# Attention scores from float32r operands of two parts, two heads in the two halves of the array, in a decoder layer with a routed feed-forward

### What is the reference?

```python
q = rope(heads(x @ W_q.T + b_q)); k = rope(heads(x @ W_k.T + b_k)); v = heads(x @ W_v.T + b_v)
scores = einsum('bhtd,bhsd->bhts', q, k)
probs  = softmax((scores + causal_mask) / sqrt(8), axis=-1)
x = layernorm(x + (probs @ v) @ W_o.T + b_o)
# feed-forward: softmax gate over 8 experts, top 2 by score + bias,
# each routed row scaled by its score: silu(r @ w1[e]) * (r @ w3[e]) @ w2[e], summed by token
x = layernorm(x + ffn(x))
```

### What does the change do?

q and k are split into two float32r parts (12 bits each, held in 4 bytes) in place of three bf16 parts (2 bytes). The contraction has 4 products of 8 channels (32 rows) and one row of zeros or shift: 33 rows for a max task, 35 for a score. Even heads stand at partitions 0 to 34 and odd heads at 64 to 98, so that two heads lie in different halves of the array's rows. Tasks now alternate between even and odd heads, and in a quad two scores are followed by two max tasks. The mask matmuls stay bf16 with 128 rows, and the one of each product stays right behind it. GpSimd and ScalarE do one rounding and one subtraction of each piece where they did two of each. The shift of a step is six transfers in place of three, and the reload of its queries six in place of four.

```diff
-PARTS = 3
+PARTS = 2
+HP = H // 2
+PG = G // 2
+SIDE = 64
 TERMS = PARTS * PARTS * C
-SHIFT = TERMS
-ROWS = 96
+ROWS_MAX = TERMS + 1
+SHIFT = ROWS_MAX
+ROWS = SHIFT + PARTS
...
-    return n, r // BPT % G, r % BPT, r // (BPT * G)
+    return n, 2 * (r // (2 * BPT) % PG) + r % 2, r // 2 % BPT, r // QT_TASKS
...
-        KA = sb("KA", [P, H, T], BF16)
-        QA = sb("QA", [P, H, QT], BF16)
+        KA = sb("KA", [P, HP, T], F32R)
+        QA = sb("QA", [P, HP, QT], F32R)
...
+            def load_keys(ps, ts, loaded):
+                for s in range(2):
+                    for b in range(2):
+                        at = s * SIDE + b * R
+                        sp.dma_start(KW[at:at + R, ps, ts], k_rows[s, :, ps, ts]).then_inc(loaded, 16)
+
+            def load_queries(ps, ts, loaded):
+                for s in range(2):
+                    at = s * SIDE
+                    sp.dma_start(QW[at:at + R, ps, :], q_rows[s, :, ps, ts]).then_inc(loaded, 16)
+                    sp.dma_start(QW[at + R:at + R + C, ps, :], q_rows[s, C:R, ps, ts]).then_inc(loaded, 16)
+                    sp.dma_start(QW[at + R + C:at + 2 * R, ps, :], q_rows[s, 0:C, ps, ts]).then_inc(loaded, 16)
...
-                for j in range(PARTS):
-                    sp.dma_start(QA[SHIFT + j:SHIFT + j + 1, bass.ts(g, G), :].rearrange("o h (b p) -> o (h b) p", p=P),
-                                 mT[j * G * BPT:(j + 1) * G * BPT, n % 2, :]).then_inc(q_shifted[g], 16)
+                for s in range(2):
+                    for j in range(PARTS):
+                        at, m = s * SIDE + SHIFT + j, (s * PARTS + j) * PG * BPT
+                        sp.dma_start(QW[at:at + 1, bass.ts(g, PG), :].rearrange("o h (b p) -> o (h b) p", p=P),
+                                     mT[m:m + PG * BPT, n % 2, :]).then_inc(q_shifted[g], 16)
...
-                last = M.matmul(dst[:, 0:w], QA[0:ROWS, h, bb * P:(bb + 1) * P], KA[0:ROWS, h, c * QT:c * QT + w], start=True, stop=True)
+                at = h % 2 * SIDE
+                last = M.matmul(dst[:, 0:w], QA[at:at + ROWS_MAX, h // 2, bb * P:(bb + 1) * P], KA[at:at + ROWS_MAX, h // 2, c * QT:c * QT + w], start=True, stop=True)
                 if diag:
                     last = M.matmul(dst[:, w - P:w], identb[:], mask_qk[:], start=False, stop=True, skip_group_check=True)
...
-                last = M.matmul(dst[:, q0:QT], KA[0:ROWS, h, bass.ts(kb, P)], QA[0:ROWS, h, q0:QT], start=True, stop=True)
+                at = h % 2 * SIDE
+                last = M.matmul(dst[:, q0:QT], KA[at:at + ROWS, h // 2, bass.ts(kb, P)], QA[at:at + ROWS, h // 2, q0:QT], start=True, stop=True)
                 if kb >= i * BPT:
                     last = M.matmul(dst[:, q0:q0 + P], identb[:], mask_kq[:], start=False, stop=True, skip_group_check=True)
...
-                    for hh in range(G):
+                    for hh in range(0, G, 2):
                         scores(t, hh)
-                        for k in ahead[hh:hh + 1]:
+                        scores(t, hh + 1)
+                        for k in ahead[hh:hh + 2]:
                             max_task(k)
```

More of the change, by code:

```diff
@@ L25 @@
 BF16 = mybir.dt.bfloat16
+F32R = mybir.dt.float32r
 I32 = mybir.dt.int32
@@ L43 @@
 SCALE = 1.0 / float(np.sqrt(np.float32(C)))
-PARTS = 3
+PARTS = 2
+HP = H // 2
+PG = G // 2
+SIDE = 64
 TERMS = PARTS * PARTS * C
-SHIFT = TERMS
-ROWS = 96
+ROWS_MAX = TERMS + 1
+SHIFT = ROWS_MAX
+ROWS = SHIFT + PARTS
+QT_TASKS = G * BPT
 MASKED = -1e30
@@ L125, in task, with max_column @@
     r = k - FIRST_TASK[n]
-    return n, r // BPT % G, r % BPT, r // (BPT * G)
+    return n, 2 * (r // (2 * BPT) % PG) + r % 2, r // 2 % BPT, r // QT_TASKS
+def max_column(hh, bb):
+    return (hh % 2) * PG * BPT + (hh // 2) * BPT + bb
 MAX_QUAD = [-1 if FIRST_TASK[n + 1] <= AHEAD else min(t for t in range(QUADS) if tasks_done(t) >= FIRST_TASK[n + 1]) for n in range(STEPS)]
@@ L198, in sem @@
             return ctx.enter_context(nc.semaphore(name))
-        q_dram = nc.dram_tensor("q_parts", [PARTS, C, H, T], BF16, kind="Internal").ap()
-        k_dram = nc.dram_tensor("k_parts", [PARTS, C, H, T], BF16, kind="Internal").ap()
+        q_dram = nc.dram_tensor("q_parts", [PARTS, C, H, T], F32, kind="Internal").ap()
+        k_dram = nc.dram_tensor("k_parts", [PARTS, C, H, T], F32, kind="Internal").ap()
         xs_dram = nc.dram_tensor("routed_rows", [XS_ROWS, W], F32, kind="Internal").ap()
@@ L236, in build @@
         e_bias = sb("e_bias", [P, E])
-        KA = sb("KA", [P, H, T], BF16)
-        QA = sb("QA", [P, H, QT], BF16)
-        pad_k = sb("pad_k", [ROWS - SHIFT, QT], BF16)
-        pad_q = sb("pad_q", [ROWS - SHIFT, QT], BF16)
+        KA = sb("KA", [P, HP, T], F32R)
+        QA = sb("QA", [P, HP, QT], F32R)
+        pads = sb("pads", [1 + PARTS, QT])
         vaug = sb("vaug", [P, BLOCKS, H, C + 1])
@@ L248, in build @@
         mpart = sb("mpart", [P, 4, TILES, G * BPT])
-        negm = sb("negm", [P, 2, 2, G * BPT])
-        msplit = sb("msplit", [P, 2, PARTS, G * BPT], BF16)
-        mT = sb("mT", [PARTS * G * BPT, 2, P], BF16)
+        negm = sb("negm", [P, 2, G * BPT])
+        msplit = sb("msplit", [P, 2, 2, PARTS, PG * BPT])
+        mT = sb("mT", [PARTS * G * BPT, 2, P])
         z2 = sb("z2", [P, 2, BPT, D])
@@ L291, in build @@
         rope = pro[:, 3 * T + 4 * QT:3 * T + 6 * QT].rearrange("p (a t) -> p a t", a=2)
-        rest = pro[:, 3 * T + 6 * QT:3 * T + 8 * QT].rearrange("p (a t) -> p a t", a=2)
-        parts = pro[:, 3 * T + 8 * QT:3 * T + 14 * QT].bitcast(BF16).rearrange("p (s a i t) -> p s a i t", s=2, a=2, i=PARTS)
+        parts = pro[:, 3 * T + 6 * QT:3 * T + 14 * QT].rearrange("p (s a i t) -> p s a i t", s=2, a=2, i=PARTS)
         def carve(mem):
@@ L385, in _ @@
             sp.dma_start(e_bias[:], bcast(a["L0_ffn_expert_bias"], 0, P)).then_inc(bias_loaded, 16)
-            rows = dict(q=q_dram.rearrange("j c h t -> (j c) h t"), k=k_dram.rearrange("j c h t -> (j c) h t"))
+            q_rows = q_dram.rearrange("j c (p s) t -> s (j c) p t", s=2)
+            k_rows = k_dram.rearrange("j c (p s) t -> s (j c) p t", s=2)
             R = PARTS * C
-            sp.wait_ge(pool_const, 3)
-            sp.dma_start(QA[SHIFT:ROWS], bcast(pad_q[:], 1, H)).then_inc(k_loaded[0], 16)
+            KW, QW = KA[:, :, :].bitcast(F32), QA[:, :, :].bitcast(F32)
+            def load_keys(ps, ts, loaded):
[9 more added lines that the diff above has]
+                    sp.dma_start(QW[at + R + C:at + 2 * R, ps, :], q_rows[s, 0:C, ps, ts]).then_inc(loaded, 16)
+            sp.wait_ge(pool_const, 2)
+            for s in range(2):
+                at = s * SIDE + TERMS
+                sp.dma_start(QW[at:at + 1], bcast(pads[0:1], 1, HP)).then_inc(k_loaded[0], 16)
             for i in range(TILES):
-                sp.dma_start(KA[SHIFT:ROWS, :, bass.ts(i, QT)], bcast(pad_k[:], 1, H)).then_inc(k_loaded[i], 16)
+                for s in range(2):
+                    at = s * SIDE + TERMS
+                    sp.dma_start(KW[at:at + 1 + PARTS, :, bass.ts(i, QT)], bcast(pads[:], 1, HP)).then_inc(k_loaded[i], 16)
             for i in range(TILES):
@@ L395, in _ @@
                 sp.wait_ge(parts_stored[i], 32)
[L397 to L405, removed]
+                halves = [(bass.ts(0, HP // 2), k_loaded[0]), (bass.ts(1, HP // 2), late_heads_loaded)] if i == 0 else [(bass.ts(0, HP), k_loaded[i])]
+                for ps, loaded in halves:
+                    load_keys(ps, ts, loaded)
+                    if i == 0:
+                        load_queries(ps, ts, loaded)
             def load_expert(e):
@@ L435, in _ @@
                     g, i = n % GROUPS, n // GROUPS + 1
-                    hs = bass.ts(g, G)
                     sp.wait_ge(st_ready, G * FIRST_QUAD[n + 1])
-                    for b in range(PARTS):
-                        sp.dma_start(QA[b * R:(b + 1) * R, hs, :], rows["q"][:, hs, bass.ts(i, QT)]).then_inc(q_loaded[g], 16)
-                    sp.dma_start(QA[SHIFT:SHIFT + PARTS, hs, :], QA[ROWS - PARTS:ROWS, hs, :]).then_inc(q_loaded[g], 16)
+                    load_queries(bass.ts(g, PG), bass.ts(i, QT), q_loaded[g])
             sp.wait_ge(pad_first_ready, 1)
@@ L487, in link @@
                 pool.wait_ge(pool_step, steps[0])
-            link(nc.gpsimd.memset(pad_k[:], 0.0))
-            nc.gpsimd.memset(pad_k[0:PARTS], 1.0).then_inc(pool_const, 1)
-            nc.gpsimd.memset(pad_q[:], 0.0).then_inc(pool_const, 1)
+            link(nc.gpsimd.memset(pads[:], 1.0))
+            nc.gpsimd.memset(pads[0:1], 0.0).then_inc(pool_const, 1)
             nc.gpsimd.memset(vaug[:, :, :, C:C + 1], 1.0).then_inc(pool_const, 1)
-            pool.wait_ge(pool_const, 3)
+            pool.wait_ge(pool_const, 2)
             link(nc.gpsimd.memset(padrow[:], 0.0))
@@ L507, in _ @@
                 for j in range(2):
[L509 to L515, removed]
+                    pool.wait_ge(rounded, 2 * i + j + 1)
```

(43 more changed lines are left out.)

### Where does the old version spend its time?

The page is one execution under the profiler, slowest core; times in us unless marked ns, Lnnn a source line. Parts: engine busy times, 40 slices in busy tenths (PEclk is TensorE's granted clock), DMA queues, the critical chain, the costliest instruction groups (busy, mean ns, idle before and its releaser), DMA issues.

```text
span 736.2 us, 11940 instructions
## 1 busy us (share of the span) xinstructions
PE 601.1 (82%) x3929; PEld 271.4 (37%) x3930; DVE 470.9 (64%) x1056; ACT 384.3 (52%) x894; POOL 150.3 (20%) x251
## 2 busy tenths in 40 slices
PE   4646069999999999999999998999997149999950
PEld 2423034444434334333333342333322126666630
DVE  1767049988898978898988887888301603333325
ACT  1230035665656656667677665776796214444423
POOL 2353100001025010060000000600000234444435
PEclk9685559999999999999999998999999559999995
DMA  6779810111012101020100000000000021111123
GB/s 168 166 158 211 111 21 19 37 47 48 20 30 76 48 1 48 1 74 5 47 1 19 1 2 1 30 2 0 3 0 1 20 67 51 53 44 50 48 71 122
DMA packets 40546, 35.38 MB, mean 48 GB/s; under 512 B 5502, under 2 KB 39048, under 8 KB 40236
## 3 DMA queue, kind: packets, MB, share of 16 engines
q1 hardware_dynamic: 33256, 23.93, 14.8%
q10 hardware_dynamic: 4932, 5.98, 2.8%
q0 software_dynamic: 2304, 4.79, 1.8%
HBM read 22.31 MB, written 10.06 MB: 44 GB/s over the span
## 4 chain that ended last, share of the span: by engine, by line
PE 62%; DVE 13%; issue 9%; DMA 9%; POOL 2%; SPq 2%; ACT 1%; ACTq 0%; DVEq 0%; POOLq 0%
PE bank L1121 14%; PE scoresT L1106 12%; PE bank L1045 9%; DVE mpart L808 7%; PE scoresT L1045 5%; PE bank L1185 5%; DMA k_parts<-pro 4%; PE scoresT L1199 4%; PE scoresT L1206 3%; DMA xres<-in_L_attn_x 3%; DMA QA<-mT 1%; PE scoresT L1108 1%; PE bank L1175 1%; PE bank L1047 1%; POOL routed_rows L549 1%
## 5 line engine op out<-in xcount | busy, mean ns | idle before, releaser
L660 ACT ACTIVATE probs<-scoresT 128x512 f32<-128x512 f32 (+3 forms) x640 | 298.9, 542 | 153.4 <-PE scoresT L1108 79.7
L808 DVE TENSOR_REDUCE mpart<-bank 128x1 f32<-128x512 f32 (+3 forms) x417 | 241.8, 608 | 35.8 <-PE bank L1047 22.2
L1106 PE MATMUL scoresT<-QA,KA 96*128 96x512 bf16 (+3 forms) x640 | 216.8, 354 | 27.2 <-DMA QA<-mT 26.4
L808 DVE TENSOR_REDUCE mpart<-scoresT 128x1 f32<-128x512 f32 (+2 forms) x223 | 131.9, 597 | 46.3 <-PE scoresT L1047 40.8
L1045 PE MATMUL bank<-KA,QA 96*128 96x512 bf16 (+3 forms) x417 | 148.8, 360 | 14.9 <-DMA QA<-q_parts 10.0
L1121 PE MATMUL bank<-probs,vaug 128*9 128x512 f32 (+3 forms) x1280 | 148.4, 536 | 0.1
L1106 PEld LDWEIGHTS scoresT<-QA,KA 96*128 96x128 bf16 x640 | 62.3, 99 | 122.7 <-ACT probs L660 58.7
L1045 PE MATMUL scoresT<-KA,QA 96*128 96x512 bf16 (+2 forms) x223 | 79.8, 364 | 5.8 <-DVE mpart L808 5.5
L1045 PEld LDWEIGHTS bank<-KA,QA 96*128 96x128 bf16 x417 | 41.5, 100 | 78.0 <-DVE mpart L808 50.2
L527 POOL CAST msplit<-negm 128x16 bf16<-128x16 f32 x16 | 3.1, 197 | 303.7 <-DVE negm L815 303.7
L1108 PE MATMUL scoresT<-mask_kq,identb 128*128 128x128 bf16 x256 | 55.9, 223 | 0.0
(11 more groups left out here) (153 smaller groups left out, 546.0 us busy)
## 6 DMA issues: line engine op xcount, KB each, us to landing
QA<-q_parts SPq DMA_DIRECT2D x36, 96.0 KB
pro<-in_L_ffn_w SPq DMA_DIRECT2D x16, 176.0 KB
probs<-routed_rows SPq DMA_DIRECT2D x40, 66.0 KB, 1.9
pro<-const_cos_sin ACTq DMA_DIRECT2D x2, 1024.0 KB
pro<-expert_rows SPq DMA_DIRECT2D x4, 512.0 KB, 5.6
KA<-pad_k SPq DMA_DIRECT2D x4, 384.0 KB
q_parts<-pro ACTq DMA_DIRECT2D x4, 384.0 KB, 9.4
k_parts<-pro ACTq DMA_DIRECT2D x4, 384.0 KB, 13.5
```

The source lines that it names most:

```text
L660: nc.scalar.activation(probs[:, t % 2, hh, q0:QT], st[:, st_bank(m), q0:QT], ACT.Exp, scale=SCALE).then_inc(exp_done, 1)
L808: V.tensor_reduce(mpart[:, n % 4, c, hh * BPT + bb:hh * BPT + bb + 1], max_bank(k)[:, 0:w], X, ALU.max).then_inc(max_read, 1)
L1106: last = M.matmul(dst[:, q0:QT], KA[0:ROWS, h, bass.ts(kb, P)], QA[0:ROWS, h, q0:QT], start=True, stop=True)
```

### How fast was the old version?

| what | value |
|---|---|
| median of the runs | 739.83 us |
| span of the profiled execution | 736.2 us |
| TensorE busy | 601.1 us (82%) |
| VectorE busy | 470.9 us (64%) |
| ScalarE busy | 384.3 us (52%) |
| GpSimd busy | 150.3 us (20%) |
| DMA | 40546 packets, 35.38 MB |

### What happened to the run time?

Run time went up by 53.3%.

The changed kernel takes 1129.39 us (median of four runs, 1123.91 to 1140.38) against 742.81 us for the kernel before (median of four, 735.85 to 746.22). It is slower by 387 us: the two medians give a ratio of 1.520, and the estimate on record is 1.533, 95% interval 1.523 to 1.543.

The account below looks back on a forecast made before the run. The prediction took TensorE and VectorE as nearly level in the loop of quads, VectorE limiting the gain. It summed 739.8 - 15 - 5 + 38 = 758 us and predicted 757 us, 8 times in 10 between 712 and 798.

Parts of the forecast that it names:

- Two heads at once cost half, 82 us less: Off-diagonal products, 384 scores and 384 tasks: two heads running at once cost half, taking 82 us off TensorE.
- Of that VectorE lets through perhaps 15 us: Loop of quads: VectorE, nearly level with TensorE, lets perhaps 15 us of the 82 us saved on TensorE through.
- Each change between a half and the whole costs 0.1 us: Diagonal masks of 128 rows: each change of the array's division costs 0.1 us, eight per quad 0.8 us.
- The 38 us of the sum: 64 quads of the diagonal: changes add 0.6 us each after some hides behind VectorE, 38 us in all.
- The prologue gives 5 us: Prologue, waiting for the stored parts: fewer, longer packets and one rounding less save 5 us.
- worse way: Score products: 4-byte operands stream at two cycles a column, nothing won off the diagonal, about 790 us; no separate chance given.
- The other rival: Diagonal: half-whole changes cost 0.02 us, 8 us in all; VectorE alone holds the loop, 715 us; no separate chance given.

### Why was the prediction wrong?

The prediction was 757 us (712 to 798), slower by about 2%. The direction was right and the size was not: 1129.4 us.

**The main cause, which the sum left out.** Every term took TensorE's granted clock as it was, 0.98 through the loop. In the changed kernel it is 0.54 there, and the loop takes 873 us in place of 465. TensorE is recorded busy in 844.77 of the 852 us from 98 to 950. What holds the clock down is that the score products use few rows of the array, in one half of it. The kernel before with nothing but its contraction cut to 36 rows, still bf16 and without pairs, had 0.54 in its loop too and took 1152.6 us for 742.1. The changed kernel with its float32r products laid over 99 rows, one head's place beside the other's, had 0.98 and took 792.7 us, 51 us above the kernel before and not 387. Filling each half with zero rows to 64 brought 1129.4 down to 975.5 us, with 0.76. The Trainium skill, "TensorE: Matmul & The Clock Gate", section "What's actually happening", puts the clock down to how busy TensorE has been of late. Read as recorded busy time, that doesn't fit here, and the measurement decides.

**"Two heads at once cost half, 82 us less."** They do run at once: two scores start together. But a pair of 512 columns took 0.33 us at full clock behind a mask or the products with the values, where the 4-byte weight load shows, and 0.25 us behind another pair, not 0.21. At half clock, where nearly all of the loop ran, eight products of 512 columns took 2.72 us where they took 1.83 before, so that the pairs lost time instead of winning it.

**"Of that VectorE lets through perhaps 15 us."** Nothing came through. In the changed kernel VectorE was no limit: busy in 78% of the loop before, in 45% after. Nor would a full clock have given the 15 us: with the halves filled by zero rows, a quad off the diagonal took 2.92 us at full clock where the kernel before took 2.81, and in it TensorE waited 0.28 us for ScalarE's exp.

**"Each change between a half and the whole costs 0.1 us."** The size was right, though it was read from a change of another kind, the one into the products with the values. A mask took 0.16 us from start to start where 128 columns stream for 0.055, in float32r and, in the kernel before cut to 64 bf16 rows, alike. The Trainium skill, "TensorEngine Tiling (Array Packing)", section "Key Properties", says that such a change drains TensorE; the trace agrees with this 0.1 us. What the sum had wrong is the number of changes and what stands beside them. It took eight changes for a quad of the diagonal, one for each of its eight masks, but there is one into each mask and one out of it: in the run with 64 bf16 rows the product ahead of a mask took 0.31 us for 0.22. In float32r that product took 0.43 us, since its weight load shows as well. At full clock a quad with four masked tasks took 3.45 us for 2.72, so 0.7 us more for the tasks' masks alone, where the sum had 0.6 us for all eight. At the low clock all masks together were worth 187 us, their own columns and the broken pairs included: without them the changed kernel took 941.9 us. The 38 us of the sum were too few by far.

**"The prologue gives 5 us."** Right in kind: the first score starts 8 us earlier, at 90.33 us for 98.38. The last store of parts took longer, 19.59 us for 15.82, but it started 8 us earlier, since the wait for the store ahead of it was 6.75 us for 11.28 and one pass on GpSimd, of 2.2 us, had gone.

**The "worse way", 4-byte operands at two cycles a column,** isn't so: over 99 rows float32r products of 512 columns came every 0.22 to 0.24 us. The other rival, that changes cost next to nothing and the kernel is faster, failed on both the changes and the clock. None of the rivals had a lower clock in it.

What stays open is the exact rule of the clock. The kernel before on 64 of its rows, all in one half, gave 0.70 and 990.4 us, on 66 rows, across the middle, 0.92 and 765.6 us, and the changed kernel with both halves filled 0.76. Whether rows, halves or the pauses at each change count most between these three wasn't told apart, and each is a single run.

### What carries over to other kernels?

Before narrowing a contraction on TensorE, or splitting the array between small products, count the clock as part of the price: here 36 rows in place of 96, all in one half, took the loop's granted clock from 0.98 to 0.54 with TensorE recorded busy nearly throughout, and running two products at once didn't pay that back (eight products in 2.72 us at half clock where they took 1.83). Look at the granted clock before the busy share, and try wider operands, zeros included, as a quick test. Masks or other products of full height should be kept out of a stretch of half-height ones, since each such product brings two changes of 0.1 us at full clock, and 4-byte weight loads show where the matmul ahead is short or the array has just been changed.

### What did the runs show that had not been expected?

- Rows of zeros made a kernel faster: 1129.4 to 975.5 us, with the same number of instructions in the score passes and no cheaper a pair at full clock (0.34 us for 0.33).
- The clock doesn't hold one value for one kind of work. With the kernel before on 66 of its rows it was 1.00 in most of the loop, yet 0.50 for 40 us with hardly a pause in TensorE's work:

```profile
460.00:480.00 20.00, 19.23 (x68) 4.96 (x65) 10.75 (x27) 7.38 (x13) 4.47 (x8) 0.50 0.00 1
480.00:500.00 20.00, 20.00 (x72) 5.28 (x70) 10.05 (x17) 9.32 (x16) 8.00 (x9) 0.50 0.08 27
```

- TensorE's busy share hides it: it rose from 82% to 91% of the span as the kernel became more than 50% slower.
